# Cross-attention phase of a decoder block: eight PSUM banks divided anew, value split and rotation moved two tiles on, a first load moved ahead

### What is the reference?

```
x = x + attn(_layernorm(x), ...)                       # first phase (a)
# second phase (b):
xn, mn = _rmsnorm(_layernorm(x), rms_scale), _rmsnorm(ctx, rms_scale)
q = einsum('BTD,NDH->BTNH', xn, q_w)
k, v = einsum('BSD,cKDH->cBSKH', mn, kv_w)
q, k = _apply_rope(q, q_pos) * HEAD_DIM ** -0.5, _apply_rope(k, k_pos)
logits = einsum('BTKGH,BSKH->BKGTS', q, k)
probs = softmax(where(mem_mask, logits, MASK_FILL))
enc = einsum('BKGTS,BSKH->BTKGH', probs, v)
x = x + einsum('BTNH,NHD->BTD', enc, out_w)
x = x + ffn(_layernorm(x), ...)                        # third and fourth phase (c, d)
```

### Which lines change?

The rota gets three banks in place of four, and its jobs for tokens are gone (for batch 0 the tokens use the jobs of the output, `OUT`). Turned probabilities get two banks in place of one. ScalarE's split of the values and VectorE's low values and rotation of the first half of the keys move from slot 1 to slot 3, and three pieces of work on the queries of `old` from slots 3, 4 and 5 to slots 1, 2 and 3. VectorE's split of the next memory in slots 14 and 15 moves to the front of the slot. In the last two steps the weights of the third phase use other banks and slots, and the output of the last batch takes two banks in turn. In the first phase the load of the second batch's tokens is issued before that of the first memory, and its statistics in the first step are taken after the last keys.

```
 a.sync:
                 first_loads(sp)
-                load_memory(sp, 0)
                 def step(new, old):
                     if following(new, B):
                         load(sp, new.b + 1)
+                    if old is None:
+                        load_memory(sp, 0)
...
 a.vector:
-                    if after:
+                    if after and old:
                         self.norm_tile(dve, N, after, x, 0)
                         self.norm_tile(dve, N, after, x, 1)
...
                     if new:
                         elu_back(3)
                         weight_low(WQ, 2)
+                    if after and old is None:
+                        for t in range(T):
+                            self.norm_tile(dve, N, after, x, t)
+                        self.norm_variance(dve, N, after)
...
 phase b:
-            KV, TOKENS, OUT, KT = 0, 2, 3, 2 + 2 * T
+            KV, OUT, KT = 0, 2, 2 + T
             Q = KT + 1
-            jobs = [(k_rope, 2, 0), (k_rope, 6, 0)]
-            for t in range(T):
-                jobs += [(xT_lo, t, 0), (x2_sb, t, 2)]
+            jobs = [(k_rope, 2, 0), (k_rope, 6, 0)] + [(x2_sb, t, 2) for t in range(T)]
             jobs += [(k_lo, 0, 0)] + [(q_cos, h, 0) for h in range(H)]
-            pT_bank = self.banks(held, "b_t", 1)[0]
-            turns = Rota(self.banks(held, "b_n", 4), jobs, B)
+            pT_banks = self.banks(held, "b_t", 2)
+            turns = Rota(self.banks(held, "b_n", 3), jobs, B)
...
 b.gpsimd:
-                            if j == 5:
+                            if j == 3:
                                 query_low(old.b, 3)
...
 b.scalar:
-                            if following(old, B) and j == 4:
+                            if following(old, B) and j == 2:
                                 query_high(old.b, 3)
...
-                            if j == 1:
+                            if j == 3:
                                 values_high(0)
...
 b.vector:
+                        if after and j >= 14:
+                            memory_low(after, j - 12)
                         if old and j >= 1:
                             p_low(old.b, j - 1)
...
-                            if older_goes_on and j == 3:
+                            if older_goes_on and j == 1:
                                 query_add(old.b, 3)
...
-                            if j == 1:
+                            if j == 3:
                                 keys(0)
...
-                            if j >= 14:
-                                memory_low(after, j - 12)
...
 b.tensor:
                     def turn_p(j):
-                        if free := earlier(p_lo, old.b, j, 1):
+                        if free := earlier(p_lo, old.b, j, 2):
                             pe.wait_ge(*free)
...
                     def out(t):
-                        bank = bank_of(OUT + 2 * t)
+                        if s <= B or t < 2:
+                            bank = bank_of(OUT + t)
+                        else:
+                            bank = turns.bank(s, out_job(s, t))
+                            pe.wait_ge(x2_sb.sem, x2_sb.upto(fin.b, t - 2))
...
                     def turn_keys():
                         bank = bank_of(KT)
+                        if s == 0:
+                            pe.wait_ge(xT_lo.sem, xT_lo.upto(0))
                         pe.wait_ge(k_rope.sem, k_rope.upto(new.b))
...
```

More of the change, by code:

```diff
@@ L1247, in gate_weight, with gate_bank, out_job @@
             def gate_weight(s, j):
-                at = {(0, 0): (0, 0), (0, 1): (0, 2), (0, 5): (1, 0), (0, 6): (1, 2), (0, 8): (2, 0), (0, 9): (2, 2), (0, 14): (3, 0), (0, 15): (3, 2),
+                at = {(0, 0): (0, 0), (0, 1): (0, 2), (0, 8): (1, 0), (0, 9): (1, 2), (0, 10): (2, 0), (0, 11): (2, 2), (0, 14): (3, 0), (0, 15): (3, 2),
                       (1, 0): (4, 0), (1, 2): (4, 2), (1, 4): (5, 0), (1, 6): (5, 2)}.get((s - B, j))
-                return at and [(at[0], at[1] + c, turns.bank(s, 2 * c)) for c in range(2)]
+                return at and [(at[0], at[1] + c, gate_bank(s, at[0], c)) for c in range(2)]
+            def gate_bank(s, i, c):
+                if i >= 4:
+                    return (turns.bank(s, OUT + 2), pT_banks[1])[c]
+                return turns.bank(s, (KV if i == 0 else KT) + c)
+            def out_job(s, t):
+                return OUT + (t if s <= B else t % 2)
             def earlier(event, b, k, back):
@@ L1376, in p_high @@
                                 act.wait_ge(*free)
-                        act.activation(p[h % 2].high[:, :, t * P:(t + 1) * P], pT_bank[:, :].rearrange("p (i s) -> p i s", i=T),
+                        act.activation(p[h % 2].high[:, :, t * P:(t + 1) * P], pT_banks[j % 2][:, :].rearrange("p (i s) -> p i s", i=T),
                                        ACT.Copy).then_inc(p_hi.sem, p_hi.unit)
@@ L1401, in tokens_high @@
                         act.wait_ge(x_turned.sem, x_turned.upto(new.b, c))
-                        source = turns.bank(s, TOKENS + 2 * c)[:, :] if new.b == 0 else nT_f[:, c, :]
+                        source = turns.bank(s, OUT + c)[:, :] if new.b == 0 else nT_f[:, c, :]
                         if c == 0 and new.b >= 1:
@@ L1527, in p_low @@
                         part = p[h % 2][:, :, t * P:(t + 1) * P]
-                        dve.tensor_tensor(part.low, pT_bank[:, :].rearrange("p (i s) -> p i s", i=T), part.high_f32(),
+                        dve.tensor_tensor(part.low, pT_banks[j % 2][:, :].rearrange("p (i s) -> p i s", i=T), part.high_f32(),
                                           ALU.subtract).then_inc(p_lo.sem, p_lo.unit)
@@ L1538, in residual @@
                         dve.wait_ge(out_ps.sem, out_ps.upto(fin.b, t))
-                        dve.tensor_tensor(res[:, t, :], turns.bank(s, OUT + 2 * t)[:, :], res[:, t, :], ALU.add).then_inc(x2_sb.sem, x2_sb.unit)
+                        dve.tensor_tensor(res[:, t, :], turns.bank(s, out_job(s, t))[:, :], res[:, t, :], ALU.add).then_inc(x2_sb.sem, x2_sb.unit)
                     def tokens_turned(c):
@@ L1552, in tokens_low @@
                         dve.wait_ge(xT_hi.sem, xT_hi.upto(new.b, c))
-                        dve.tensor_tensor(nT.low[:, c, :], turns.bank(s, TOKENS + 2 * c)[:, :], nT[:, c, :].high_f32(), ALU.subtract).then_inc(xT_lo.sem, xT_lo.unit)
+                        dve.tensor_tensor(nT.low[:, c, :], turns.bank(s, OUT + c)[:, :], nT[:, c, :].high_f32(), ALU.subtract).then_inc(xT_lo.sem, xT_lo.unit)
                     def keys(g):
@@ L1711, in turn_p @@
                         for i in range(T):
-                            mm = pe.transpose(pT_bank[:, i * P:(i + 1) * P], soft[:, tile(old.b, j), i * P:(i + 1) * P], self.ident[:, :])
+                            mm = pe.transpose(pT_banks[j % 2][:, i * P:(i + 1) * P], soft[:, tile(old.b, j), i * P:(i + 1) * P], self.ident[:, :])
                         mm.then_inc(pT_ps.sem, pT_ps.unit)
@@ L1739, in turn_x @@
                     def turn_x(c):
-                        bank = bank_of(TOKENS + 2 * c)
+                        bank = bank_of(OUT + c)
                         if c == 0:
@@ L1745, in out @@
                     def out(t):
-                        bank = bank_of(OUT + 2 * t)
+                        if s <= B or t < 2:
+                            bank = bank_of(OUT + t)
+                        else:
+                            bank = turns.bank(s, out_job(s, t))
+                            pe.wait_ge(x2_sb.sem, x2_sb.upto(fin.b, t - 2))
+                        if s == B and t == 1:
+                            pe.wait_ge(gates.split_lo.sem, gates.split_lo.upto(0))
+                        if s == B + 1 and t == 0:
+                            pe.wait_ge(gates.split_lo.sem, gates.split_lo.upto(3))
                         if t == 0:
@@ L1819, in step @@
                         for i, c, bank in gate_weight(s, j) or ():
-                            if (i, c) in ((0, 0), (0, 1), (4, 0), (4, 1)):
-                                if freed := turns.freed(s, 2 * c):
+                            if (i, c) in ((0, 0), (0, 1), (1, 0), (1, 1)):
+                                if freed := turns.freed(s, (KV if i == 0 else KT) + c):
                                     pe.wait_ge(*freed)
+                            if (i, c) == (4, 0):
+                                pe.wait_ge(*turns.freed(s, OUT + 2))
+                            if (i, c) == (4, 1):
+                                pe.wait_ge(p_lo.sem, p_lo.upto(B - 1))
                             gates.turn(pe, i, c, bank)
```

### What does the profiler show before the change?

One profiled execution on the slowest core, in us unless ns is written; L12 is line 12 of the kernel. 1 busy time (PEld: TensorE's weight loads), 2 busy tenths in 40 slices (PEclk: granted clock), 3 DMA queues, 4 the chain that ended last, 5 costly groups with the idle time before them and its releaser, 6 DMA issues.

```text
span 3123.5 us, 39398 instructions
## 1 busy us (share of the span) xinstructions
PE 3007.7 (96%) x14628; PEld 2515.5 (81%) x14628; DVE 1942.9 (62%) x4095; ACT 1304.6 (42%) x2511; POOL 912.8 (29%) x681
## 2 busy tenths in 40 slices
PE   7999999999979999999999999999999999999999
PEld 6888888888867777777777777888888888888887
DVE  6888888888767777777777766324332233332355
ACT  4444343434356666666666653112121121112243
POOL 0101010111367677767676750000000000000144
PEclk9999999999989999999999999999999999999999
DMA  7777777878532433243324331211121111211386
GB/s 206 190 208 209 212 202 206 211 203 206 184 95 86 120 97 108 82 123 96 109 82 117 88 122 68 68 41 55 49 59 41 41 49 54 60 27 44 131 288 227
DMA packets 319631, 380.07 MB, mean 122 GB/s; under 512 B 15312, under 2 KB 175056, under 8 KB 319440
## 3 DMA queue, kind: packets, MB, share of 16 engines
q1 hardware_dynamic: 319440, 377.56, 41.8%
HBM read 232.80 MB, written 130.02 MB: 116 GB/s over the span
## 4 chain that ended last, share of the span: by engine, by line
PE 82%; DVE 7%; issue 5%; ACT 3%; POOL 1%; SPq 1%; DMA 0%; DVEq 0%
PE c_p L132 11%; PE c_p L131 11%; PE c_p L130 11%; PE a_p L131 5%; PE a_p L130 5%; PE a_p L132 5%; PE b_n L130 3%; PE b_n L132 3%; PE b_n L131 3%; PE b_t L1712 2%; PE d_p L131 2%; PE d_p L130 2%; PE d_p L132 2%; PE a_p L1012 2%; PE a_r L954 2%
## 5 line engine op out<-in xcount | busy, mean ns | idle before, releaser
L1305 POOL TENSOR_SCALAR b_soft<-b_soft,b_one_in_sum 128x512 f32<-128x512 f32 x256 | 400.5, 1566 | 259.0 <-DVE b_one_in_sum L1509 259.0
L1972 ACT ACTIVATE c_gate<-c_p,c_bias 128x512 f32<-128x512 f32 x180 | 124.2, 690 | 682.6 <-PE c_p L132 682.6
L2002 DVE TENSOR_TENSOR c_gate<-c_gate,c_gate 128x512 f32<-128x512 f32 x64 | 44.2, 691 | 502.7 <-ACT c_gate L1972 502.7
L1528 DVE TENSOR_TENSOR b_p_lo<-b_t,b_p_hi 128x512 fp32r<-128x512 f32 x256 | 174.4, 681 | 192.0 <-ACT b_p_hi L1377 190.4
L351 POOL TENSOR_TENSOR kept_scale<-c_ln_ve,minus_half 128x4 f32<-128x4 f32 x16 | 16.1, 1009 | 880.0 <-DVE c_ln_ve L343 880.0
L1368 ACT ACTIVATE b_soft<-b_soft,b_minus_top 128x512 f32<-128x512 f32 x256 | 186.0, 726 | 165.8 <-DVE b_minus_top L1520 159.4
L1377 ACT ACTIVATE b_p_hi<-b_t 128x512 fp32r<-128x512 f32 x256 | 151.9, 593 | 147.5 <-PE b_t L1712 146.3
L351 POOL TENSOR_TENSOR a_ln_sc<-a_ln_ve,minus_half 128x4 f32<-128x4 f32 x16 | 16.3, 1017 | 635.8 <-DVE a_ln_ve L343 635.8
L648 ACT ACTIVATE a_elu<-a_p 128x512 f32<-128x512 f32 x128 | 75.5, 589 | 286.7 <-PE a_p L132 286.7
L1712 PE MATMUL b_t<-ident,b_soft 128*128 128x128 f32 x1024 | 157.3, 276 | 33.1 <-DVE b_p_lo L1528 33.0
L1712 PEld LDWEIGHTS b_t<-ident,b_soft 128*128 128x128 f32 x1024 | 124.1, 142 | 66.0 <-DVE b_p_lo L1528 41.8
(11 more groups left out here) (295 smaller groups left out, 9610.8 us busy)
## 6 DMA issues: line engine op xcount, KB each, us to landing
a_mem_moving<-in_ctx SPq DMA_DIRECT2D x64, 256.0 KB, 5.2
a_mem_turned<-in_ctx SPq DMA_DIRECT2D x16, 1024.0 KB, 9.2
x<-a_mem_turned SPq DMA_DIRECT2D x16, 1024.0 KB, 7.8
a_res<-in_x SPq DMA_DIRECT2D x16, 1024.0 KB, 6.3
x<-a_res SPq DMA_DIRECT2D x16, 1024.0 KB, 5.3
b_memT_f<-x SPq DMA_DIRECT2D x16, 1024.0 KB, 5.9
b_x<-x SPq DMA_DIRECT2D x16, 1024.0 KB, 5.5
b_res<-x SPq DMA_DIRECT2D x16, 1024.0 KB, 5.5
```

The lines of the kernel that those rows point to most:

```text
L1305: pool.tensor_scalar(soft[:, at, :], soft[:, at, :], one_in_sum[:, at:at + 1], None, ALU.mult).then_inc(p_norm.sem, p_norm.unit)
L1528: dve.tensor_tensor(part.low, pT_bank[:, :].rearrange("p (i s) -> p i s", i=T), part.high_f32(), ALU.subtract).then_inc(p_lo.sem, p_lo.unit)
L1972: act.activation(gate[j % 2][i][:, :], gating.banks[(3 * j + i) % 6][:, :], ACT.Tanh if g == "c" else ACT.Sigmoid, bias=added[:, i, j:j + ...
```

### What were the times without the change?

| what | value |
|---|---|
| time, median of 3 (lowest to highest) | 3125.34 us (3122.75 to 3126.17) |
| the profiled execution: its own time | 3125.27 us |
| the profiled execution: span | 3123.5 us, 39398 instructions |
| granted TensorE clock, mean over the span | 0.992 |
| TensorE busy | 3007.7 us (96%) |
| VectorE busy | 1942.9 us (62%) |
| ScalarE busy | 1304.6 us (42%) |
| GpSimd busy | 912.8 us (29%) |
| TensorE's share of the chain that ended last | 82% |

### What was predicted before the run?

TensorE was taken to bound the second phase, losing time to waits on other engines' low halves. Terms of 37, 22, 3 and 4 us made 66; 3125.3 - 66 + 8 = 3067 us, range 3046 to 3098 us.

### Faster or slower?

The kernel now needs 2.5% less time.

The changed kernel takes 3045.37 us (median of 4 executions, 3043.98 to 3046.57) against 3124.07 us of the kernel before on the same chip: a ratio of 0.9747, 95% interval 0.973 to 0.9764, 79 us less. It is 0.6 us under the lower end of the predicted range. The profiled execution took 3046.57 us, its span is 3044.8 us, 78.7 us shorter than before.

A forecast was written before the change was run, and what follows sets the result against it.

The forecast's parts named there:

- the sum: Forecast for the whole kernel: 66 us of TensorE's waits won, 8 us given back, from 3125.3 to 3067 us.
- The keys' wait: Second phase, turn of keys: TensorE waits 15 times, 41.0 us in all, for GpSimd's low tokens; 37 us counted as won.
- The residual that ended at 1288.96: Second phase, step shown: read as the second output tile's, freeing the keys' bank before TensorE came to them at 1289.81.
- the 8 us until the queries need the low tokens: Second phase: the queries were said to need the low tokens only some 8 us later, so the keys' wait should go.
- The turned probabilities: Second phase: TensorE waits 33.0 us for VectorE to empty the only bank; two banks were to win 22 us.
- Low memory: Second phase, keys' and values' products: 8.0 us of waits for the low memory; placing it ahead in its slot wins 3.
- The first phase: First phase: wait of 5.7 us for the low query weights, from VectorE standing at the tokens' load; 4 us counted.
- The 8 us given back: Loss counted for shorter steps with VectorE's and GpSimd's work unchanged, three banks coupling outputs, values and keys, and last steps' waits.
- The strongest way to the other side: Three-bank rota, later rotation: TensorE waits for VectorE at output tiles two and three, 83 us, about 3142 us; slower: chance 0.06.

### Why the prediction missed its range, with its main mechanism right

The prediction was 3067 us, with 3046 to 3098 us as the range; 3045.4 us were measured, 79 us less than before where 58 were forecast. The main cause of the outcome was named rightly. In the kernel before, the turn of keys waited in each step for GpSimd's low tokens, not because keys need tokens but because in the rota of PSUM banks the keys' bank came after a job for tokens that for 15 of the 16 batches is not in PSUM. With that wait alone taken away the kernel before went from 3122.2 to 3071.9 us, 50 us; with that wait alone put back the changed kernel went to 3133.2 us, 88 us more. The other 26 to 28 us of the gain came with the second bank for turned probabilities, the new slots, the rota of three banks and the first phase together.

- **The step that failed: the sum held waits only.** It took the time that TensorE spends on its matmuls as fixed; with the same 14628 matmuls it fell by 17.3 us. The larger part of this is the clock, a term that the sum put at nothing. In the kernel before, 5 of 13 waits of 2.5 us at the keys were followed by some 3.5 us at half the TensorE clock, in which a matmul of 512 columns took 0.63 us in place of 0.39. Up to the end of the second phase matmuls at half clock cost 19.2 us before and 9.8 us after, 9.4 us less. The profile of before says so already: its mean granted clock of 0.992 over 3123.5 us leaves some 25 us, idle time included, and one of the 40 slices is below nine tenths, where the second phase fills. The other 8 us are at full clock, 6.3 of them in thirteen steady steps. There the time that is neither a listed wait nor half clock is 747 to 748 us in the four kernels with two banks for turned probabilities, and 751 to 755 us in the three with one; what in it is short stalls was not separated. In the page "TensorE: Matmul & The Clock Gate", Part 1, the Trainium skill says "the default state is throttled, and activity releases the throttle"; the trace agrees in those five steps, where the granted clock fell to 0.50 behind the idle stretch (in one of them the wait ended at 1166.48 us and the clock fell about 1 us later) and was 1.00 again while TensorE was kept busy; in the other eight steps it stayed at 1.00 behind a wait just as long.
- **The keys' wait, counted at 37 of 41.0 us.** The wait itself was right: 1.5 us are left of it and 1.1 us moved to the queries. With the clock it was worth 50 us in the kernel before, and not 37. Two readings behind the term were off, and neither hurt it. The residual that ended at 1288.96 in the step shown is that of the third output tile; the second tile's, which frees the bank after the change, ended at 1285.49, so there was more room than the prediction said. And the 8 us until the queries need the low tokens held the wait itself: after the change the queries' first product on low tokens starts 5.7 us after the keys (1256.20 against 1250.50), and 0.9 us after the low tokens are done.
- **The turned probabilities, counted at 22 of 33.0 us.** The wait itself shrank by 26.8 us, but a wait of the encodings grew by 12.2 us. With one bank again, the changed kernel was only 8 us slower, while all that the change adds to the freed keys was worth 26 to 28 us. So as a price of the second bank beside the new slots, 22 us was too large; what the bank wins without them was not run.
- **Low memory, counted at 3 of 8.0 us.** The wait fell to 0.8 us; with all of the second phase's old slots the time was the same (3045.8 us), as the encodings' wait shrank when this one returned. Worth nothing beside two banks for turned probabilities.
- **The first phase, counted at 4 us.** With the old first phase the changed kernel took 3047.0 us, not to be told apart from 3045.4. In the trace the wait of 5.7 us for the low query weights is gone, and one of 2.0 us for the next weights stands in its place.
- **The 8 us given back.** The listed waits fell by 61.3 us in all, against the 58 us of the whole sum; so the balance of the waits was right to 3 us, with the encodings' wait as most of what was given back. That so close a balance came out of terms that missed singly is in part luck.
- **The strongest way to the other side**, a rota of three banks in which the output's second and third tile wait for the later rotation at 83 us, did not come: no such wait is in the list of after, and the 5.5 us per step that it was priced with stood on no row. A slower kernel was nearer than that, though, on another path. With the keys' wait in place all the rest of the change made the kernel 11 us slower (3133.2 against 3122.2 us): TensorE came 1 us earlier to the same release, the idle time was gathered into one wait of 3.5 us per step, and a stretch at half clock went with it in 13 of 13 steps.

Of the 78.7 us by which the span got shorter, 61.3 are listed waits, 9.4 the clock during matmuls, and 8 busy time at full clock that was not traced to a line.

### What carries over to other kernels?

A rota of buffers ties jobs that have nothing to do with each other: where a job is skipped in most rounds but keeps its place, look whether its successor waits for its event, and free it first; here that alone was 50 of 79 us. The parts of a change need not add up: taken out singly, the others were worth 10 us, and together 26 or more. Price a wait on TensorE by its length and by the granted clock behind it, since a long one costs more than its idle time. And when only some of several waits in a round are removed, look at where the next one ends: if its release does not move, the idle time is gathered there, and the kernel can get slower.

### What did the runs show of the hardware that was not expected?

How a given idle time is cut matters as much as its sum. With 54.0 us of waits in thirteen steady steps, none over 2.54 us, 8.5 us went to half clock; with 53.8 us, of which 45.9 stood in thirteen waits of 3.5 to 4.1 us, 30.7 us did (27.2 of them while TensorE worked), and in steady steps whose waits were 1.2 us or less none. In nine of the thirteen steps with the long wait the stretch at half clock began before the engine was at work again: the turn of keys, its first work, took 1.08 or 1.09 us in place of 0.66. In the other four the keys were turned at full speed and the stretch began behind them. Half clock that falls in idle time costs nothing, so a sum of the granted clock overstates the loss unless it is taken over busy time.

```profile
core 0: us, PE busy (x) PEld busy (x) DVE busy (x) ACT busy (x) POOL busy (x), PEclk, DMA share, GB/s
1286.00:1292.00 6.00, 2.76 (x13) 1.94 (x11) 4.00 (x9) 2.81 (x6) 5.45 (x4) 0.97 0.08 8
1292.00:1295.00 3.00, 2.73 (x11) 2.56 (x12) 0.12 (x1) 0.75 (x2) 0.18 (x1) 0.50 0.88 328
1295.00:1300.00 5.00, 5.00 (x25) 4.12 (x24) 2.74 (x9) 3.12 (x7) 3.97 (x3) 0.99 0.47 177
```

These three windows are of the changed kernel with the keys' wait put back, in one of the nine steps: idle from 1288.77 to 1292.28, half clock in the whole window from 1292 to 1295, and nearly full speed after. The first window's 0.97 shows that the clock fell before TensorE was released.
